# An eigenvalue from eleven squarings and a vector in a four-layer graph kernel on eight cores

**Trace summary.** One profiled execution on the slowest core, in us unless ns is written; L12 is line 12 of the kernel. 1 busy time (PEld: TensorE's weight loads), 2 busy tenths in 40 slices (PEclk: granted clock), 3 DMA queues, 4 the chain that ended last, 5 costly groups with the idle time before them and its releaser, 6 DMA issues.

```text
span 365.1 us, 4947 instructions; the slowest of 8 cores (361.6 to 365.1 us)
## 1 busy us (share of the span) xinstructions
PE 320.3 (88%) x1639; PEld 228.5 (63%) x1639; DVE 227.0 (62%) x758; ACT 190.2 (52%) x413; POOL 87.1 (24%) x128
## 2 busy tenths in 40 slices
PE   1789999999889998799988999799998879888882
PEld 1756666666434545586476979666766755666752
DVE  1886888744778766812154374790248585899766
ACT  3166667664387552424535455454223146989750
POOL 0655676542000000200000010020011160055542
PEclk9999999999999999899999999989999987999997
DMA  7999000000000000000000000000000035500001
GB/s 180 292 324 333 19 0 1 3 0 0 0 2 1 0 0 1 2 0 0 2 0 0 3 0 0 2 1 0 2 1 0 2 84 133 131 0 2 3 3 57
DMA packets 4681, 14.43 MB, mean 40 GB/s; under 512 B 816, under 2 KB 1456, under 8 KB 4272
## 3 DMA queue, kind: packets, MB, share of 16 engines
q1 hardware_dynamic: 4656, 14.12, 13.4%
HBM read 10.45 MB, written 0.52 MB: 30 GB/s over the span
## 4 chain that ended last, share of the span: by engine, by line
PE 71%; DVE 16%; issue 4%; ACT 3%; POOL 3%; DMA 2%; SPq 0%; DVEq 0%; ACTq 0%; POOLq 0%
PE PS L412 9%; PE PS L1287 8%; PE PS L1363 7%; PE PS L1304 7%; PE PS L348 6%; PE PS L350 6%; PE PS L349 6%; PE PS L364 3%; PE PS L1376 3%; DVE ST L304 3%; DMA X<-in_x 2%; PE PS L1519 2%; PE PS L356 2%; POOL RSTD L318 2%; PE PS L1470 2%
## 5 line engine op out<-in xcount | busy, mean ns | idle before, releaser
L412 PE MATMUL PS<-powers 128*128 128x512 f32 x208 | 66.0, 445 | 8.1 <-DVE powers L468 3.3
L318 POOL TENSOR_TENSOR RSTD<-VE,MHALF 128x4 f32<-128x4 f32 (+2 forms) x26 | 28.3, 1087 | 113.3 <-DVE NMEAN L313 113.3
L412 PEld LDWEIGHTS PS<-powers 128*128 128x128 f32 x208 | 38.5, 193 | 26.4 <-issue 9.7
L348 PE MATMUL PS<-mats,hnL 128*128 128x512 f32 x88 | 41.9, 477 | 3.1 <-DVE hnL L1011 1.5
L617 ACT ACTIVATE GA<-PS,GB 128x128 f32<-128x128 f32 (+3 forms) x72 | 27.4, 425 | 29.0 <-PE PS L1376 16.6
L349 PE MATMUL PS<-mats,hnH 128*128 128x512 f32 x88 | 35.5, 404 | 0.0
L350 PE MATMUL PS<-mats,hnH 128*128 128x512 f32 x88 | 35.5, 403 | 0.0
L337 ACT ACTIVATE hn<-XR,NBIAS,RSTD 128x128 f32<-128x128 f32 x56 | 22.9, 484 | 21.2 <-POOL NBIAS L327 21.2
L927 DVE BATCH_NORM_STATS2 bst<-H 128x6 f32<-128x512 f32 x32 | 20.6, 685 | 19.4 <-ACT H L573 19.4
L468 DVE CAST powers<-PS 128x512 fp32r<-128x512 f32 x26 | 17.9, 687 | 21.1 <-PE PS L412 21.0
L1287 PE MATMUL PS<-aggS,W 128*128 128x512 f32 x64 | 30.0, 594 | 0.0
(11 more groups left out here) (237 smaller groups left out, 604.6 us busy)
## 6 DMA issues: line engine op xcount, KB each, us to landing
XR<-in_x SPq DMA_DIRECT2D x7, 512.0 KB, 14.8
W<-in_blocks SPq DMA_DIRECT2D x1, 3008.0 KB, 28.1
powers<-qk SPq DMA_DIRECT2D x12, 128.0 KB, 2.3
mats<-qk SPq DMA_DIRECT2D x12, 128.0 KB, 2.3
adjT<-in_adjT SPq DMA_DIRECT2D x1, 1024.0 KB, 6.7
adjN<-in_adjN SPq DMA_DIRECT2D x1, 1024.0 KB, 13.5
ROW<-in_rows SPq DMA_DIRECT2D x1, 704.0 KB, 19.0
X<-in_x SPq DMA_DIRECT2D x1, 512.0 KB, 8.9
```

Source lines behind the costliest of these rows:

```text
L318: g.tensor_tensor(ln_of(RSTD, j), ln_of(VE, j), MHALF[:, 0:LN_TILES[j]], ALU.pow).then_inc(ln_rstd, 1)
L348: t.matmul(ps, low[:, m, :], matH[:, m, :], start=start and m == 0, stop=False)
L412: last = t.matmul(bank(EIG[n % 2]), eig_src(s)[:, m, r * P:(r + 1) * P], eig_src(s)[:, m, :], start=m == 0, stop=m == NT - 1)
```

**Old kernel.**

| | before |
|---|---|
| median of 3 runs | 366.55 us (366.3 to 367.22) |
| profiled execution, its own time | 366.87 us |
| its span on the slowest core | 365.1 us |
| spans of the eight cores | 361.6 to 365.1 us |
| granted TensorE clock of the cores, mean | 0.975 to 0.993 of full speed |
| TensorE / VectorE / ScalarE / GpSimd busy | 320.3 / 227.0 / 190.2 / 87.1 us |
| share of the chain that ended last: TensorE, VectorE, ScalarE | 71%, 16%, 3% |
| products of eigenvalue blocks (L412) | 208 of 445 ns mean, 66.0 us busy |

**Task.**

```python
def layer0(features, A, ...):                 # all 16 graphs, batch norm over (b, n)
    agg = einsum('nm,bmd->bnd', A_hat, features)
    h = relu(batchnorm(agg.reshape(-1, d) @ W1.T + b1))
    return batchnorm(h @ W2.T + b2)
...                                            # layer 1: graph conv + LSTM windows; layer 2: graph conv
def layer3(x, L, adjacency, ...):
    eig = jnp.linalg.eigvalsh(L)
    lam_max = eig[-1] + 1e-08
    L_norm = 2.0 * L / lam_max - jnp.eye(N)
    xp = einsum('mn,bnf->bmf', L_norm, x)
    h = relu(layernorm(xp @ Wc + bc))
    ...                                        # attention, feed-forward
for layer in (layer0, layer1, layer2, layer3): x = x + layer(relu(layernorm(x)), ...)
```

**Change tried.** There are eleven squarings, and no thirteenth product. The last squaring's copies also add up each row. The row sums are the start vector; TensorE multiplies it by the power twice over, once as a row spread over all partitions and once as columns, and the quotient is formed from that vector. The eight blocks inside the second pass are moved: six blocks stand in the first batch-norm gap, four in the second, six in the next layer-norm gap. The traces are taken before squarings 5, 8 and 10 in place of 3, 6 and 9.

```diff
-SQUARINGS = 12
+SQUARINGS = 11
-E_BN1, E_PASS, E_BN2, E_LN1, E_LSTM, E_LN2, E_LN3 = (0, 4), (4, 12), (12, 16), (16, 24), (24, 36), (36, 48), (48, 52)
-NORMED = (3, 6, 9)
+E_BN1, E_BN2, E_LN1, E_G1, E_LSTM, E_LN2 = (0, 6), (6, 10), (10, 16), (16, 20), (20, 32), (32, 44)
+NORMED = (5, 8, 10)
-BLOCKS_BY_ACT = [n for n in range(NT * SQUARINGS) if (n % 2 == 0 and not E_PASS[0] <= n < E_PASS[1] and not E_LSTM[0] <= n < E_LSTM[1])]
+BLOCKS_BY_ACT = [0, 1, 2, 3, 6, 8, 10, 11, 12, 14, 16, 18] + [n for n in range(*E_LN2) if n % 2 == 0 or n >= NT * (SQUARINGS - 1)]
...
+            if s == SQUARINGS - 1:     # act_block
+                a.activation(eig_dst(s)[:, r, :], bank(EIG[n % 2]), ACT.Copy, scale=norm_scale, accum_out=row_sums[:, r:r + 1]).then_inc(e_act, 1)
...
                 def layer1():          # ScalarE
-                    for k in range(OWN):
-                        act_block(act, E_LN1[0] + 2 * k)
-                        act_norm_relu(act, LN_L1 + k, 0, k, hn[:, k])
+                    act_blocks(act, (E_LN1[0], E_LN1[0] + 4))
+                    act_norm_relu(act, LN_L1, 0, 0, hn[:, 0])
+                    act_blocks(act, (E_LN1[0] + 4, E_LN1[1]))
+                    act_norm_relu(act, LN_L1 + 1, 0, 1, hn[:, 1])
...
                 def heads():           # ScalarE
+                    act.wait_ge(e_vec, 1)
+                    a.activation(vec_row, bank(EIG[1]), ACT.Copy).then_inc(e_row, 1)
+                    act.wait_ge(e_row, 1)
+                    a.activation(GA[:, 1, 2, :], vec_row, ACT.Square, accum_out=den).then_inc(e_den, 1)
                     for k in range(OWN):
                         act_norm_relu(act, LN_L3 + k, 0, k, hn[:, k])
...
                     for i in range(GRAPHS):   # VectorE, second pass
-                        if i == GRAPHS - 1:
-                            dve_scale(dve, NORMED[0])
...
-                        n = E_PASS[0] + i - PASS_SLOT
-                        if E_PASS[0] <= n < E_PASS[1]:
-                            dve_block(dve, n)
-                        if n == E_PASS[1]:
-                            dve_trace(dve, NORMED[0])
...
+                def vector_applied(m): # VectorE
+                    if m == 0:
+                        dve.wait_ge(e_row, 1)
+                    last = v.scalar_tensor_tensor(GA[:, 0, m, :], vec_row, 1.0, adjT[:, m, :], ALU.mult, ALU.mult, accum_out=applied[:, m:m + 1])
+                    if m == NT - 1:
+                        step(last)
+                        dve.wait_ge(e_vec, 2)
+                        v.scalar_tensor_tensor(GA[:, 1, 1, 0:NT], applied, 1.0, bank(EIG[0])[:, 0:2 * NT:2], ALU.mult, ALU.mult, accum_out=num).then_inc(nd_ok, 1)
...
                 def layer2():          # VectorE, in it
+                        if k == 0:
+                            dve_block(dve, E_LN2[0] + NT + 3)
+                            dve_trace(dve, NORMED[2])
+                            dve_scale(dve, NORMED[2])
...
-                            dve_blocks(dve, (E_LN3[0], E_LN3[0] + 2))
+                            dve.wait_ge(e_act, act_kept(E_LN2[1]))
+                            v.tensor_copy(start_vec[:], row_sums).then_inc(e_start, 1)
 
                 def laplacian():
                     own_moments(LN_L3, 1)
                     rows_split(2, 0)
-                    dve_blocks(dve, (E_LN3[0] + 2, E_LN3[1]))
-                    quotient_sums()
+                    vector_applied(0)
+                    vector_applied(1)
                     rows_split(2, 1)
+                    vector_applied(2)
+                    vector_applied(3)
 
                     dve.wait_ge(nd_ps, 1)
+                    dve.wait_ge(e_den, 1)
...
                 def second_pass():     # TensorE
+                    pe_blocks(pe, E_BN1)
                     pe.wait_ge(h_kept, GRAPHS)
-                    pe_blocks(pe, E_BN1)
                     for i in range(GRAPHS):
-                        if i == GRAPHS - 1:
-                            pe_norm(pe, NORMED[0])
...
-                        n = E_PASS[0] + i - PASS_SLOT
-                        if E_PASS[0] <= n < E_PASS[1]:
-                            pe_blocks(pe, (n, n + 1))
                     pe_blocks(pe, E_BN2)
...
                 def layer1():          # TensorE
-                    pe_blocks(pe, (E_LN1[0], E_LN1[0] + NT))
+                    pe_blocks(pe, E_LN1)
...
                 def layer2():          # TensorE
                     for k in range(OWN):
                         t.matmul(bank(3 * k + 1), w("L2_w2_loop"), h1F[:, k, :], start=True, stop=False)
+                        if k == 0:
+                            pe_norm(pe, NORMED[2])
                         pe_block(pe, n + 4 + k)
...
-                    pe_blocks(pe, E_LN3)
+                    eig_vector()
+                    keep_warm(bank(0), 8)
+
+                def eig_vector():
+                    power = eig_src(SQUARINGS)
+                    pe.wait_ge(e_start, 1)
+                    for m in range(NT):
+                        last = t.matmul(bank(EIG[1]), start_vec[:, m:m + 1].to_broadcast([P, P]), power[:, m, :], start=m == 0, stop=m == NT - 1)
+                    last.then_inc(e_vec, 1)
+                    for r in range(NT):
+                        for m in range(NT):
+                            last = t.matmul(bank(EIG[0])[:, 2 * r:2 * r + 2], power[:, m, r * P:(r + 1) * P], start_vec[:, m:m + 1].to_broadcast([P, 2]), start=m == 0, stop=m == NT - 1)
+                    last.then_inc(e_vec, 1)
 
                 def heads():           # TensorE
                     for k in range(OWN):
                         over_nodes_split(bank(4 * k), hnH[:, k], hnL[:, k], stop=False, pe=pe, parts=2 * (2 * OWN + k))
-                        if k == 0:
-                            pe.wait_ge(nd_ok, 1)
-                            t.matmul(bank(7)[:, 0:2], ones[:], num_den, start=True, stop=True).then_inc(nd_ps, 1)
+                    pe.wait_ge(nd_ok, 1)
+                    t.matmul(bank(EIG[0])[:, 2 * NT:2 * NT + 1], ones[:], num, start=True, stop=True).then_inc(nd_ps, 1)
                     pe.wait_ge(lamI_ok, 1)
```

More of the change, by code:

```diff
@@ L71 @@
 PACKED = (3, 4)
-E_BN1, E_PASS, E_BN2, E_LN1, E_LSTM, E_LN2, E_LN3 = (0, 4), (4, 12), (12, 16), (16, 24), (24, 36), (36, 48), (48, 52)
-PASS_SLOT = 5
-NORMED = (3, 6, 9)
+E_BN1, E_BN2, E_LN1, E_G1, E_LSTM, E_LN2 = (0, 6), (6, 10), (10, 16), (16, 20), (20, 32), (32, 44)
+NORMED = (5, 8, 10)
 LSTM_HALVES = [2, 2, 2, 0, 2, 2, 2, 1, 1, 2, 0, 2, 2, 0, 1, 1, 2, 0, 0, 0]
 assert sum(LSTM_HALVES) == 2 * (E_LSTM[1] - E_LSTM[0])
-BLOCKS_BY_ACT = [n for n in range(NT * SQUARINGS) if (n % 2 == 0 and not E_PASS[0] <= n < E_PASS[1] and not E_LSTM[0] <= n < E_LSTM[1])]
+BLOCKS_BY_ACT = [0, 1, 2, 3, 6, 8, 10, 11, 12, 14, 16, 18] + [n for n in range(*E_LN2) if n % 2 == 0 or n >= NT * (SQUARINGS - 1)]
 TILES = OWN * NT
@@ L147, in build @@
         lamI = sb("lamI", [P, P])
+        start_vec = sb("start_vec", [P, NT], F32R)
         Dg = sb("Dg", [P, NT, P])
@@ L154, in build @@
         aggS = sb("aggS", [P, 2, NODES])
-        rowsum, colsum, deg, dinv, rabs, any_, num_parts, den_parts, trace_parts = (tiny[:, NT * i:NT * i + NT] for i in range(9))
+        rowsum, colsum, deg, dinv, rabs, any_, applied, eig_vec, trace_parts = (tiny[:, NT * i:NT * i + NT] for i in range(9))
         rmax, shift, rshift, trace, inv_trace, norm_scale, lam = (tiny[:, 9 * NT + i:9 * NT + i + 1] for i in range(7))
-        num_den = tiny[:, 9 * NT + 8:9 * NT + 10]
+        den, num = (tiny[:, 9 * NT + 7 + i:9 * NT + 8 + i] for i in range(2))
+        row_sums = tiny[:, 9 * NT + 9:9 * NT + 9 + NT]
         NB = adjN
@@ L192, in build @@
             XW = sb("XW", [P, OWN, NODES], where=late)
+        vec_row = GA[:, 1, 3, :]
         vT = sb("vT", [P, OWN, NT, D])
@@ L264, in build @@
             sem(n) for n in ("rabs_ok", "rmax_ok", "rmaxT_ok", "c11_ok", "shift_ps", "rshift_ok", "pa_scaled", "pa_ok"))
-        e_done, e_act, e_dve, e_trace, e_sum, e_total, e_scale = (
-            sem(f"eig_{n}") for n in ("done", "act", "dve", "trace", "sum", "total", "scale"))
+        e_done, e_act, e_dve, e_trace, e_sum, e_total, e_scale, e_start, e_vec, e_row, e_den = (
+            sem(f"eig_{n}") for n in ("done", "act", "dve", "trace", "sum", "total", "scale", "start", "vec", "row", "den"))
         stacked = [[sem(f"stacked{k}_{pair}") for pair in range(HEADS // 2)] for k in range(OWN)]
@@ L434, in act_block @@
             act.wait_ge(e_done, n + 1)
-            a.activation(eig_dst(s)[:, r, :], bank(EIG[n % 2]), ACT.Copy, scale=norm_scale if s in NORMED else 1.0).then_inc(e_act, 1)
+            if s == SQUARINGS - 1:
+                a.activation(eig_dst(s)[:, r, :], bank(EIG[n % 2]), ACT.Copy, scale=norm_scale, accum_out=row_sums[:, r:r + 1]).then_inc(e_act, 1)
+            else:
+                a.activation(eig_dst(s)[:, r, :], bank(EIG[n % 2]), ACT.Copy, scale=norm_scale if s in NORMED else 1.0).then_inc(e_act, 1)
```

(61 more changed lines are left out.)

**After the run.** The kernel now needs 0.9% less time.

The changed kernel takes 363.31 us (median of 4 runs, 362.65 to 364.2) against 366.61 us for the kernel before: a ratio of 0.991, 95% interval 0.9883 to 0.9936, or 3.3 us less. The forecast was 361.2 us.

The account below looks back on a forecast made before the run. TensorE was taken to set the pace where the change acts. The terms, 8.6 - 0.9 - 0.4 - 0.6 - 1.4 = 5.3 us saved, gave 361.2 us, range 358.8 to 363.6.

Parts of the forecast that it names:

- The second pass: Second pass of L1304: without eight eigenvalue blocks and one normalization it ends 8.6 us earlier, at 1.77 us a graph.
- The first gap: First batch-norm gap: two added blocks start before the last evacuation of H, while TensorE waits, and should cost nothing.
- The second gap and the layer norm: Second gap: two blocks behind a DVE copy, 0.9 us lost; layer-norm gap: six blocks, split products 0.4 us later.
- The normalization in layer 2: Layer 2: a normalization now stands between its products, about 0.6 us lost waiting for the trace.
- The heads: Heads: vector and warming products 0.5 to 1 us, exposed last sum about 1.2 us less quotient's removal; together 1.4 us lost.
- its way to 368 us: Rival: costly narrow-product weight loads, late hn and lower clock after idle gaps give everything back, about 368 us; slower 0.03.

**Why the prediction came out too low by 2 us, though its direction and range held.**

The measured 363.31 us lies 0.3 us inside the upper end of the forecast range, 358.8 to 363.6 us. One step was far off, the heads; the others came out near their forecasts.

**The second pass was the gain, as forecast.** The prediction put 8.6 us on taking eight eigenvalue blocks and a normalization out of a pass in which TensorE has no gap. The pass shrank from 36.3 to 28.2 us (first to last product start, mean of eight cores), 8.1 us; with only the blocks put back into it the kernel took 371.13 us in place of 363.31. Of that difference the blocks are 6.8 us, read on the one core whose clock stayed full through the pass; on the other seven the granted clock also fell to 0.50 around the start of the pass. The 0.5 us missing lies in the 1.77 us for each graph, read from the pass's first stretch: over the whole pass it was 1.80, since TensorE now waits behind every second graph for hr, its operand, which ScalarE writes. A block set there had hidden that wait: a graph between two blocks took 1.72 us, so a block cost some 0.83 us and not its whole 0.91.

**The first gap cost nothing, as forecast.** It took 7.54 us before and 7.55 after, although it holds six blocks instead of four.

**The second gap and the layer norm.** Forecast: 0.9 and 0.4 us lost, to two blocks behind a VectorE copy and a wait for ScalarE. On the four cores of before that had full clock there, the stretch went from 18.9 us to 20.1, so 1.2 us. On the other four TensorE's clock had fallen in layer 1's split products (0.79 granted from 150 to 158 us), and they took 20.4 to 20.5 us; after the change no core fell there. The mean lost less than 0.5 us, which the prediction had not foreseen: as far as the forecast goes, luck. It has a pattern, though. With four blocks in the layer-norm gap the clock fell there on four of eight cores, with none on all eight (the run with the blocks back in the pass), and with six on none of the 40 cores of the changed kernel and of the four kernels that differ from it at the heads alone.

**The normalization in layer 2.** Forecast 0.6 us; the end of layer 2 went from 10.3 to 11.1 us, 0.8 lost.

**The heads: this step failed, in size.** The prediction gave 0.5 to 1 us to the vector's sixteen narrow products (2 columns each), the eight warming products (products whose result is not used) and ScalarE's copy and square ahead of the normalizing, 1.2 us to a last sum that now follows the split products, and 1.4 us to the heads together. They lost 3.4 us (14.6 to 18.0, mean of eight cores). Two errors stand in this, of opposite sign. The work itself cost less than was forecast: on the one core at full clock the heads lost 0.6 us. On the other seven TensorE's granted clock fell to 0.50, the lower level, during the vector's products, and they took 18.3 to 18.4 us, 3.2 more than the spared core. The timelines give narrow products 2.85 us for 1.84 and warming products 3.76 for 2.03, and the first two split products took 0.43 us each for 0.23. The prediction had a lower clock only in its way to 368 us, with a chance of a few per cent; it should have stood in the sum.

**What the clock fell for.** Ahead of the fall TensorE sat idle for 2.0 us, waiting for the start vector, and then had sixteen products of 2 columns. With the idle time filled by the same warming products, seven cores of the profiled execution still fell (363.35 us); with 128 columns in place of 2, six (363.51 us); with both, three, and the kernel took 360.67 us, near the 361.2 forecast. On the mean core these won 2.0, 1.3 and 3.7 us against the changed kernel. Some 1.0 of the 2.0 us may be the place of the warming products alone, as the next number shows; so the wait and the narrow products each seem to have a part, with the shares not settled. Leaving the warming products out won 1.0 us on the mean core and nothing on the slowest (363.19 us), because its two slowest cores stayed at half clock longer at the heads (18.1 us) and fell again in the projections. The Trainium skill ("TensorE: Matmul & The Clock Gate", section "HAM oscillation — how this bites in real kernels") describes waits of about 3 to 5 us that leave the array idle, after which the next products run at the lower clock. This case's traces agree only in part: here the wait was 2.0 us, and filling it was not enough by itself.

**Main cause.** The time fell by 3.3 us because the second pass, where TensorE is the limit, became 8.1 us shorter without the eight blocks and the normalization, and it fell by no more mainly because the heads gave back 3.4 us, 2.8 of it by the half clock on seven of eight cores. Why three cores still fell with both remedies, and why some cores fall a second time in the projections, stays open.

**What to carry to other kernels.**

Work set between the products of a saturated stretch costs nearly its whole duration there (0.83 of 0.91 us a block here), while the same work in a gap that waits for another engine can be free. A replacement with fewer operations can still lose: sixteen narrow products behind a 2 us wait took 1.84 us at full clock, but on seven of eight cores the clock fell in them, and they and the products behind them ran at half clock. So price such a stretch at either level of the clock before adding it to a sum. Where the slowest of several cores sets the time, a remedy that spares some of the cores may show nothing: look at the mean core and at the count of cores that fell, over more than one execution.

**What the runs showed of the hardware that had not been expected.**

- Products with 2 moving columns took as long as products with 128 on cores at full clock: sixteen took 1.84 us and 1.89 us, 0.115 and 0.118 us each; each has its own 128x128 weight load. So the columns did not set the spacing here. The Trainium skill ("TensorE: Matmul & The Clock Gate", section "Back-to-back issue gap") says that in a stream of weight loads and products both set the spacing; the equal times do not contradict this, but its about 81 ns for a pair with 128 columns is below what these rows show.
- The warming products themselves ran at half clock, 3.76 us in place of 2.03, where they stood behind the fall. There they held up the split products: without them the heads took 17.0 us in place of 18.0.
- In the projections the eight cores of one execution took from 19.1 to 21.5 us in the kernel before, according to whether and for how long their clock fell there; it fell at that place in five to eight of the eight cores of every kernel of this case.
